# Attention stage of a layered kernel: gating and a residual sum on GpSimd, a normalisation on ScalarE, all places of the weave set anew

## What was changed

- GpSimd multiplies the heads' output by the gate (`gated`), and VectorE then has one product with the norm's factor; before, VectorE did both products, the first from PSUM in two halves. ScalarE for this copies the output out of PSUM in two halves and squares it from SBUF in one more instruction; before, it squared straight from PSUM.
- GpSimd adds the two residuals (`x1s = x1a + x1`) before the MLP's output is there, and VectorE has one instruction for `x2` in place of two.
- ScalarE computes the normalised routed rows `xn2` as scale and bias, GpSimd the bias (`shift_r`) for it; before, VectorE computed `xn2`.
- The places of nearly all parts are other numbers. On PE the order stays as it was but for the small product with `w_ba`, which stood between the products with `w_qk` and the transposes of `og` and now stands after the product with `w_vg`. On ACT the four copies into `Y` no longer stand right ahead of the tanh of `w_qk`'s product and of `ogT`, but in the middle of the stage. On POOL a stage's order was ro, dm, kc, vb, gg, rstd_r, gv, gx, rstd_b, rq, head; it is now ro, gated, rstd_r with shift_r, vb, gg, dm, gv, gx, rstd_b, x1s, rq, head, kc.

```diff
@@ pool()
                 def head(n):
-                    yield 1529
+                    yield 2125
...
                 def front(n):
-                    yield 16
+                    yield 1024
                     # gv, gx
-                    yield 137
+                    yield 1571
                     # rq
-                    yield 2517
+                    yield 589
                     # dm
-                    yield -2596
+                    yield 2484
                     # kc
-                    yield 2710
+                    yield 3569
                     # vb, then gg
...
                 def back1(n):
-                    yield 2164
+                    yield 2840
                     g_.wait_ge(ro_sum, n + 1)
                     self.rsqrt(ro[:, :], ro[:, :], 1.0 / HD, 1e-6).then_inc(ro_ready, 1)
+                    yield -5479
+                    g_.wait_ge(o_used, n + 1)
+                    g_.wait_ge(kvg_ready, 3 * n + 3)
+                    need(g_, og_ready, n)
+                    g_.tensor_tensor(gated[:, :, :], os_[:, :].rearrange("p (h k) -> p h k", k=HD), gg[n % RING][:, :, :], ALU.mult).then_inc(gated_ready, 1)
 
                 def back2(n):
-                    yield 126
+                    yield 1089
                     g_.wait_ge(square_b, n + 1)
                     self.rsqrt(rstd_b[:, :], sq_sum[:, :], 1.0 / D, 1e-6).then_inc(rms_b, 1)
+                    yield -3033
+                    g_.wait_ge(x1a_ready, n + 1)
+                    need(g_, x2_ready, n)
+                    g_.tensor_tensor(x1s[:, :], x1a[:, :], x1[n % XRING][:, :], ALU.add).then_inc(x1s_ready, 1)
 
                 def route(n):
-                    yield -60
+                    yield 415
                     g_.wait_ge(stats_r, n + 1)
-                    self.rsqrt(rstd_r[:, :], mv["r"][:, 1:2], 1.0, 1e-5).then_inc(rstd_r_ready, 1)
+                    need(g_, xn2_ready, n)
+                    self.own_pool.done(self.rsqrt(rstd_r[:, :], mv["r"][:, 1:2], 1.0, 1e-5))
+                    g_.tensor_scalar(shift_r[:, :], mv["r"][:, 0:1], rstd_r[:, :], -1.0, ALU.mult, ALU.mult).then_inc(rstd_r_ready, 1)
@@ pe()
                 def head(n):
-                    yield 2510
+                    yield 2956
                     # h turned
-                    yield 2934
+                    yield 3371
                     # w_ba
...
                 def front(n):
-                        yield (-258, 371)[i]
+                        yield (58, 184)[i]
                         # w_qk, w_vg
...
                 def back2(n):
-                    yield 84
+                    yield 159
                     # og turned
-                    yield 468
+                    yield 440
                     # w_o
@@ act()
                 def blocks(n):
-                    yield 104
+                    yield -907
...
                 def back1(n):
...
                     for to, frm in halves:
-                        e = sc.activation(os_[to, :], bank[frm, 7, 0:D], ACT.Square)
-                    e.then_inc(o_square, 1)
+                        e = sc.activation(os_[to, :], bank[frm, 7, 0:D], ACT.Copy)
+                    e.then_inc(o_used, 1)
+                    sc.wait_ge(o_used, n + 1)
+                    sc.activation(osq[:, :], os_[:, :], ACT.Square).then_inc(o_square, 1)
...
                 def route(n):
+                    yield 977
+                    sc.wait_ge(rstd_r_ready, n + 1)
+                    sc.wait_ge(x2_ready, n + 1)
+                    sc.activation(xn2[q][:, :], x2[q][:, :], ACT.Identity, bias=shift_r[:, :], scale=rstd_r[:, :]).then_inc(xn2_ready, 1)
@@ dve()
                 def back1(n):
...
                     v.wait_ge(ro_ready, n + 1)
+                    v.wait_ge(gated_ready, n + 1)
                     need(v, og_turned, n)
-                    for to, frm in halves:
-                        x = v.tensor_tensor(o3[to], bank[frm, 7, 0:D].rearrange("p (h k) -> p h k", k=HD), over_hd(ro[:, :])[to], ALU.mult)
-                    x.then_inc(o_used, 1)
-                    v.wait_ge(o_used, n + 1)
-                    v.wait_ge(kvg_ready, 3 * n + 3)
-                    v.tensor_tensor(o3, o3, gg[u][:, :, :], ALU.mult).then_inc(og_ready, 1)
+                    v.tensor_tensor(o3, gated[:, :, :], over_hd(ro[:, :]), ALU.mult).then_inc(og_ready, 1)
 
                 def back2(n):
...
-                    v.scalar_tensor_tensor(x2[q][:, :], bank[:, 2, 0:D], RES * 0.5, x1a[:, :], ALU.mult, ALU.add).then_inc(p_used, 1)
-                    v.wait_ge(p_used, n + 1)
-                    v.tensor_tensor(x2[q][:, :], x2[q][:, :], x1[n % XRING][:, :], ALU.add).then_inc(x2_ready, 1)
+                    v.scalar_tensor_tensor(x2[q][:, :], bank[:, 2, 0:D], RES * 0.5, x1s[:, :], ALU.mult, ALU.add).then_inc(x2_ready, 1)
...
                 def route(n):
-                    v.tensor_scalar(xn2[q][:, :], x2[q][:, :], mv["r"][:, 0:1], rstd_r[:, :], ALU.subtract, ALU.mult).then_inc(xn2_ready, 1)
```

More of the change, by code:

```diff
@@ L759, in attention @@
             rated = sb("rated", [P, 4, TILES])
+            osq, gated, x1s, shift_r = sb("osq", [P, D]), sb("gated", [P, H, HD]), sb("x1s", [P, D]), sb("shift_r", [P, 1])
+            gated_ready, x1s_ready = (self.sem("at_" + n) for n in ("gated_ready", "x1s_ready"))
             heads = lambda k: slice(HG * k, HG * (k + 1))
@@ L781, in attention @@
                 sem(n) for n in ("o_square", "ro_sum", "ro_ready", "o_used", "og_ready", "og_turned", "ogT_ready", "wo_mm", "xa_ready", "x1a_ready"))
-            square_b, rms_b, h2_ready, h2_turned, h2T_ready, fc_mm, tanh_b, aT_ready, p_mm, p_used, x2_ready = (
-                sem(n) for n in ("square_b", "rms_b", "h2_ready", "h2_turned", "h2T_ready", "fc_mm", "tanh_b", "aT_ready", "p_mm", "p_used", "x2_ready"))
+            square_b, rms_b, h2_ready, h2_turned, h2T_ready, fc_mm, tanh_b, aT_ready, p_mm, x2_ready = (
+                sem(n) for n in ("square_b", "rms_b", "h2_ready", "h2_turned", "h2T_ready", "fc_mm", "tanh_b", "aT_ready", "p_mm", "x2_ready"))
             stats_r, rstd_r_ready, xn2_ready, xn2_turned, xn2T_ready, logit_mm, logit_kept = (
@@ L850, in front @@
                     g_.tensor_tensor(vb[u][:, :, :], vg[:, 0:H, :], over_hd(half4[q][:, b, :]), ALU.mult).then_inc(kvg_ready, 1)
-                    yield -1819
+                    yield 1087
                     need(g_, og_ready, n - RING + 1)
@@ L904, in front @@
                         freed[no] = (silu, 2 * n + i + 1)
-                    yield 1194
+                    yield 1214
                     sums = bank[:, 0, 16:16 + 3 * H]
@@ L915, in front @@
                     freed[0] = (dc_ready, n + 1)
-                    yield 2273
+                    yield 2854
                     pe_.wait_ge(qg_ready, n + 1)
                     turned(flat(qg), 3, qg_turned, qgT_ready, n + 1)
-                    yield -362
+                    yield 1021
                     pe_.wait_ge(tq_ready, n + 1)
@@ L930, in back1 @@
                     b, q, u = n % B, n % 2, n % RING
-                    yield 526
+                    yield 553
                     pe_.wait_ge(nw_ready, n + 1)
@@ L939, in back1 @@
                     freed[4] = (W_ready, n + 1)
-                    yield -500
+                    yield -3484
                     pe_.wait_ge(kvg_ready, 3 * n + 2)
@@ L947, in back1 @@
                     for ch in range(NC):
-                        yield (-4122, 1798, 2194, 2479)[ch]
+                        yield (-7656, 2407, 2853, 2889)[ch]
                         if ch == 0:
@@ L959, in back1 @@
                         m.then_inc(qS_mm, 1)
-                        yield (1353, 2167, -2943, -5709)[ch]
+                        yield (1694, 2484, -2201, -9583)[ch]
                         pe_.wait_ge(us_ready, 4 * n + ch + 1)
@@ L968, in back1 @@
                     freed[5] = (us_ready, 4 * (n + 1))
-                    yield 1588
+                    yield -1970
                     pe_.wait_ge(Bc_ready, n + 1)
@@ L987, in back2 @@
                     freed[7] = (x1a_ready, n + 1)
-                    yield 1225
+                    yield 1291
                     pe_.wait_ge(h2_ready, n + 1)
@@ L993, in back2 @@
                             if f % 2 == 0:
-                                yield (1558, 1558, 1848, 2190)[2 * k2 + f // 2]
+                                yield (2151, 2151, 2453, 2713)[2 * k2 + f // 2]
                             if f == 0:
@@ L1005, in back2 @@
                             if f % 2 == 0:
-                                yield (2508, 2508, 84, -650)[f // 2]
+                                yield (2892, 2892, -1534, -8633)[f // 2]
                             if f == 0:
@@ L1012, in back2 @@
                     m.then_inc(p_mm, 1)
-                    freed[2] = (p_used, n + 1)
+                    freed[2] = (x2_ready, n + 1)
                 def route(n):
-                    yield 960
```

(97 more changed lines are left out.)

13 lines of the change are left out of this document (7 added, 6 removed).

## The program it belongs to

```python
def attn(x, ...):                       # gated delta rule, then an MLP
    h = rmsnorm(x, ln1_w)
    q = l2norm(silu(h @ qw)); k = l2norm(silu(h @ kw)); v = silu(h @ vw)
    beta = sigmoid(h @ bw)
    g = -exp(A_log) * softplus(h @ aw + dt_bias)
    # per token: S = exp(g) S ; S += (beta k)(v - k S) ; o = q S
    gate = silu(h @ gw)
    o = rmsnorm(o, onorm_w) * gate      # per head of 32
    x1 = x + (o @ ow) * RES_SCALE
    h2 = rmsnorm(x1, ln2_w)
    return x1 + silu(h2 @ fcw) @ pw * RES_SCALE

x = x + 0.5 * ffn(layernorm(x), ...)    # routed experts
x = x + attn(layernorm(x), ...)
x = x + 0.5 * ffn(layernorm(x), ...)    # routed experts
```

## The kernel as it stood

| | before |
|---|---|
| median of three runs | 3478.57 us (3476.78 to 3479.32) |
| the profiled execution's own time | 3475.64 us |
| its span in the trace | 3473.8 us |
| granted TensorE clock over the span | 0.959 of full speed |
| 1600 to 2200 us: tiles passed | 25 (24 us each) |
| 1600 to 1700 us: busy PE, DVE, ACT, POOL | 95.17, 81.18, 53.31, 57.92 us |
| 1050 to 1100 us (filling): busy PE, DVE, ACT, POOL | 31.07, 45.57, 14.04, 34.28 us |
| 2400 to 2500 us (draining): busy PE, DVE, ACT, POOL | 84.97, 72.67, 45.59, 27.44 us |
| mean time on POOL of the power in `rsqrt`: ro, rstd_b, rstd_r | 1708, 557, 537 ns |
| mean time on POOL of dm, vb, gg, gv, gx | 1266, 830, 722, 615, 397 ns |

### Its profile

The page is one execution under the profiler, slowest core; times in us unless marked ns, Lnnn a source line. Parts: engine busy times, 40 slices in busy tenths (PEclk is TensorE's granted clock), DMA queues, the critical chain, the costliest instruction groups (busy, mean ns, idle before and its releaser), DMA issues. The chain is left out here.

```text
span 3473.8 us, 93417 instructions
## 1 busy us (share of the span) xinstructions
PE 3088.7 (89%) x38298; PEld 2697.6 (78%) x38300; DVE 2409.5 (69%) x5265; ACT 1410.1 (41%) x2992; POOL 1661.0 (48%) x1800
## 2 busy tenths in 40 slices
PE   8449999999956999999999999999884499999998
PEld 8339999999934777777777777777663499999998
DVE  6756666666448888888888888887646566666664
ACT  2053333333323455555554554554440533333333
POOL 2115555555266565565555555654212145555552
PEclk9999999999967999999999999999995599999999
DMA  6602222222100000000000000000001022232221
GB/s 205 179 25 65 67 68 68 67 68 56 25 22 9 18 19 19 19 19 19 18 21 18 19 19 19 16 13 13 14 17 43 25 67 67 67 68 67 68 56 24
DMA packets 122631, 154.42 MB, mean 44 GB/s; under 512 B 27873, under 2 KB 108385, under 8 KB 122081
## 3 DMA queue, kind: packets, MB, share of 16 engines
q1 hardware_dynamic: 82608, 97.03, 8.9%
q0 software_dynamic: 30720, 42.62, 7.5%
q10 hardware_dynamic: 8880, 8.79, 0.7%
HBM read 101.34 MB, written 55.45 MB: 45 GB/s over the span
## 5 line engine op out<-in xcount | busy, mean ns | idle before, releaser
L683 DVE TENSOR_TENSOR act_low<-th,act 128x512 fp32r<-128x512 f32 x320 | 392.7, 1227 | 223.6 <-ACT act L660 223.6
L660 ACT ACTIVATE act<-th 128x512 fp32r<-128x512 f32 x320 | 202.3, 632 | 631.8 <-DVE th L680 631.8
L583 PE MATMUL bank<-dT,wg 128*128 128x256 f32 x1280 | 368.7, 288 | 3.0 <-DVE dT_low L667 3.0
L583 PE MATMUL bank<-wd,act 128*128 128x256 f32 x1280 | 360.5, 282 | 2.1 <-DVE act_low L683 1.8
L583 PE MATMUL bank<-dT,wu_low 128*128 128x256 f32 x1280 | 361.6, 282 | 0.0
L583 PE MATMUL bank<-dT_low,wu 128*128 128x256 f32 x1280 | 361.1, 282 | 0.0
L583 PE MATMUL bank<-dT_low,wg 128*128 128x256 f32 x1280 | 361.1, 282 | 0.0
L583 PE MATMUL bank<-dT,wu 128*128 128x256 f32 x1280 | 360.7, 282 | 0.0
L583 PE MATMUL bank<-dT,wg_low 128*128 128x256 f32 x1280 | 360.6, 282 | 0.0
L583 PE MATMUL bank<-wd_low,act 128*128 128x256 f32 x1280 | 360.4, 282 | 0.0
L583 PE MATMUL bank<-wd,act_low 128*128 128x256 f32 x1280 | 359.4, 281 | 0.0
(11 more groups left out here) (269 smaller groups left out, 8730.2 us busy)
## 6 DMA issues: line engine op xcount, KB each, us to landing
stage<-in_wg SPq DMA_DIRECT2D x16, 1024.0 KB, 4.9
stage<-in_wu SPq DMA_DIRECT2D x16, 1024.0 KB, 5.0
stage<-in_wd SPq DMA_DIRECT2D x16, 1024.0 KB, 5.4
x<-in_x SPq DMA_DIRECT2D x16, 512.0 KB, 5.4
tmp_xn<-xn ACTq DMA_DIRECT2D x16, 512.0 KB, 6.0
x<-tmp_x SPq DMA_DIRECT2D x64, 128.0 KB, 2.1
out<-x SPq DMA_DIRECT2D x64, 128.0 KB, 1.7
tmp_xn<-xn SPq DMA_DIRECT2D x64, 128.0 KB, 1.9
```

Source lines behind the costliest of these rows:

```text
L583: m = nc.tensor.matmul(out, left[x].bitcast(F32R), right[y].bitcast(F32R), start=first and n == 0, stop=last and n == 2)
L660: nc.scalar.activation(act_[par][0][:, 2 * r:2 * r + 2, :].rearrange("p f w -> p (f w)").bitcast(F32R), th[q][:, :], ACT.Copy).then_inc(ac ...
L683: v.tensor_tensor(rest.bitcast(F32R), th[q][:, :], lead, ALU.subtract).then_inc(act_ready, 1)
```

## Expected

TensorE, busy 95 of 100 us, was taken to set the pace. Credit less debit came to 64 tiles at -0.07 us, about -4 us, giving 3474 us, with 3450 to 3502 us in 8 of 10 cases.

## Measured

The kernel now needs 2.2% more time.

| | before | after |
|---|---|---|
| median | 3477.68 us (3476.07 to 3479.32, 4 runs) | 3559.18 us (3547.28 to 3560.84, 4 runs) |
| ratio | 1 | 1.0225 (95% interval 1.0205 to 1.0245) |
| span of the profiled execution | 3473.8 us | 3558.2 us |

The change makes the kernel 81.5 us slower. The prediction was 3474 us with a range up to 3502.

What follows compares the result with a forecast made beforehand.

Steps and rivals of the forecast that it cites:

- Both pieces stay back to back in the new order, so this part stays: TensorE's two waits a tile of 0.46 us for the copy of `us`, about 0.9 us, were forecast to stay unchanged.
- The credit: `w_o`'s weight load, 0.90 us late behind `ogT`, should stop waiting: some 0.25 us a tile, 64 tiles, 15 us at most.
- VectorE's 1.7 us a tile: Work taken off VectorE, busy 81 of 100 us; forecast to bring nothing by itself, as TensorE hardly waited for it.
- The debit: GpSimd's run ahead of `rstd_b`, about 10 us from `ro`'s start, delays `h2`, giving back 0.1 to 0.3 us a tile.
- The strongest case against: GpSimd's chain ends 0.4 us behind TensorE every stage: 64 times 0.35 us, 3501 us; no own chance, slower overall 0.33.
- Filling and draining change little.: The start and end of attention, outside its steady part, were forecast to change little; no size was given.

## Afterwards

### Why the prediction was wrong

**The main cause.** 3474 us were predicted, about 4 us less than before, and 3559.18 us measured. In every tile ScalarE makes four copies of a block `us`, one for each chunk of 32 tokens, and TensorE waits visibly for the third and the fourth. The new places put ScalarE's four copies into `Y` (2.63 us) between these two, just where TensorE has nothing else to do but wait for the fourth. That wait grew from 0.46 us to 1.39 us in three stages of four and to 1.74 us in the fourth, and the stretches at half the granted clock that came with it made 17 of the 48 stages in the middle of attention 1.6 us longer than the others. With nothing but these copies moved to a free place in the changed kernel, between `h` and `hT`, it took 3476.98 us instead of 3559.18: 82 us, against the 81.5 us that the change had cost.

Added up for the 48 middle stages, with the same kernel that has its copies between `h` and `hT` (23.80 us a stage) for comparison: the stages that kept the full clock take 24.64 us, 0.84 us more, which is most of the 0.98 us by which the waits for `us` rose (1.90 - 0.92), and makes 40 us; the clock makes 17 times 26.23 - 24.64 = 1.6 us, 27 us. Draining, with its 13 stages, took 15.7 us more (294.5 against 278.8). That is the 82 us, to within 1 us. Between the kernel before and the one with the copies in the free place two more things cancel: leaving the old place gave near 20 us (the kernel before took 3458.10 us with its copies between `h` and `hT`), and the rest of the change cost 18.9 us (3476.98 against 3458.10).

Point by point, as the prediction put it:

- *"Both pieces stay back to back in the new order, so this part stays" (the two waits of 0.46 us a tile).* This is the step that failed. That TensorE's two pieces stand back to back was right, and is just what makes the wait exposed; but how long it is depends on what stands ahead of the copy of `us` on ScalarE. The prediction followed the copies into `Y` away from their old place and did not ask where they went. Their new place, 2093 of 3000 in the stage (the -907 of the diff), lies between the third copy (1887) and the fourth (2461); all three numbers stand in the changed program. The Trainium skill, "PSUM — Partial Sum Buffer", section "Engine vs sequencer instructions", states that ScalarE's queue is strict FIFO, and the trace agrees: in one stage the third copy started at 1876.45 us, the copies into `Y` at 1876.86, the fourth copy only at 1880.13.
- *The clock was not thought of.* At 95 per cent busy it had stood at 1.00 for 1200 us, and the prediction took it as given. In the changed kernel the products with `w_p` took 5.41 us instead of 3.72 where it fell to 0.50. The Trainium skill, "TensorE: Matmul & The Clock Gate", section "What's actually happening", says that the gate knows two rates, 1.2 and 2.4 GHz, and sets them by how busy TensorE has been of late; the trace agrees in the two levels, 0.50 and 1.00 granted.
- *The credit, 0.25 us a tile for `w_o`'s load behind `ogT`, 15 us.* Right in mechanism, and in size for the copies alone: with them between `h` and `hT` in the kernel before, `w_o`'s products started 0.24 us earlier in the stage, and the kernel took 3458.1 us, 20 us less. The changed kernel got less of it: there the load no longer waits for `ogT`, but the products with `w_o` start 8.01 us after those with `w_p`, only 0.06 us earlier than before (7.92 with the copies in the free place).
- *VectorE's 1.7 us a tile bring nothing, as TensorE hardly waited for it.* Borne out: the load on VectorE fell from 81 to 77 us in 100, and with `Y` out of the way in both, the kernel with the moved work was the slower one, by 18.9 us.
- *The debit, a long run of GpSimd ahead of `rstd_b` that makes TensorE wait for `h2`, 0.1 to 0.3 us a tile.* Wrong in its mechanism. It rested on a misread order: `dm` does not stand ahead of `gv` in the new program, as the description ahead of the prediction says, but behind `rq` (in the trace after it starts at 1922.62 us, and `gv` at 1915.39), so 1.3 us of the run were not there. The run was also added up too long: about 10 us from `ro`'s start were counted, where the mean times of before give some 7.5 us with `dm` in it and 6.2 without, and after the change it took 7.8 us to the end of `gx`, 1.8 of them idle. GpSimd stood idle for 1.62 us before `rstd_b`, and still for 0.38 us in the changed kernel with `Y` in the free place; TensorE had no wait for `h2` from 1600 to 2200 us in any kernel here. The strongest case against, 3501 us by this chain, was thus a wrong rival, and the range that leaned on it was too narrow.
- *"Filling and draining change little."* Missed by 24 us between the two profiled executions: 9.7 us in filling and 14.6 us in draining. With the copies between `h` and `hT` the changed kernel's draining took 278.8 us as against 279.9 before, so that part was `Y` as well. That kernel's filling took 180.9 us as against 170.6 and stays slower. Which of the new places does this was not tried.

What remains of the 18.9 us beside these 10 us of filling lies in the stages: 23.80 us with the moved work, 23.60 without, both with `Y` in the free place. In the stage the products with `W` begin 8.96 us after those with `w_p` in one and 8.79 us in the other (medians of 48 stages), so most of it is lost on the way through `og`, `w_vg`, `w_ba` and `w_o`. The traces of the two point at two places. With the moved work the weight load for the transpose of `og` waited 0.61 us for VectorE's `og`, which now comes over ScalarE's square and GpSimd, in each of 25 stages; without it no such wait is there from 1600 to 2200 us:

```profile
1917.77 0.20 PEld L892 LDWEIGHTS bank<-const,og 128*128 128x128 f32 x2 [0.61 <-DVE og L1295]
```

From the start of that transpose to what follows the products with `w_vg` it is 2.06 us instead of 1.97, and from the start of the `w_o` products, ahead of which the short products with `w_ba` now stand, to those with `W` it is 1.04 us instead of 0.96 (medians of 48 stages). No run separates the two.

### What to carry to other kernels

When the order of an in-order queue changes, check for every wait that is exposed today what will stand ahead of its releaser tomorrow, not only what leaves the places that hurt; a block of 2.6 us on a half-idle engine cost more here than all the work that the change moved. Long copies with slack belong where their engine already waits for the critical one: with the same four copies in another place the same kernel was 82 us faster. And work taken off VectorE, for which TensorE did not wait, brought nothing by itself, while the way round over the other engines had its price.

### What the runs showed of the hardware

The granted clock did not follow TensorE's idle time per stage. The changed kernel with the copies into `Y` put ahead of `h` on ScalarE left TensorE idle for about 2.0 us in each stage (0.46, 0.46 and 1.06 us) and kept 1.00 from 1200 to 2400 us. With these copies ahead of the tanh of `w_qk`'s product it was idle for 1.6 us in a stage (0.46, 0.46 and 0.66 us), and this kernel fell to 0.50 in 23 of 48 stages, which took 27.2 to 28.1 us instead of 24.3 to 25.6. The kernel before, with 0.92 us of idle time, never fell there. So the sum of the idle time did not decide. Where in the stage it lies, and beside which work, may; what exactly sets the clock these runs do not show.

In the changed kernel itself the longer wait was the riskier one: 8 of the 12 waits of 1.74 us in the middle stages were followed by a fall, and 9 of the 36 waits of 1.39 us.

A fall made a stage 1.6 us longer in the changed kernel, where it covered the sixteen products with `w_p` (1.69 us longer under it), and 2.8 us longer (27.5 against 24.7 in the mean) with the copies ahead of the tanh, where each lasted about twice as long.
